# The end of the channel selection: last counting pass of batch 7 by signs on ScalarE, two batches summed there, W_base in eight buffers, its split placed by VectorE

### What does this kernel compute?

```python
# layer 1: x and ctx_4096 are (8, 256, 1024), k = 154 of C = 256 channels
cm = jnp.moveaxis(channel_map, 1, 2)                # channel_map = ctx_4096
_, topk_idx = jax.lax.top_k(cm, k)                  # per batch and position
mask = zeros.at[b_idx, l_idx, topk_idx].set(1.0)
crucial = moveaxis(mask) * xn                       # xn = layernorm(x)
subcrucial = (1 - moveaxis(mask)) * xn
c_max, c_avg = max(crucial, axis=1), mean(crucial, axis=1) * (C / k)
s_max, s_avg = max(subcrucial, axis=1), mean(subcrucial, axis=1) * (C / (C - k))
A_S1 = norm_active(conv1d(concat([c_max, c_avg]), conv_w))   # batch norm, relu, sigmoid
A_S2 = norm_active(conv1d(concat([s_max, s_avg]), conv_w))
x = x + crucial * A_S1 + subcrucial * A_S2
# layers 2 to 4 work on one token after the other; the last one holds
base_out = layernorm(x) @ W_base.T + b_base
```

### What does the change do?

For batch 7 the fourth steering writes `lower`, and ScalarE makes a fifth sign pass into `above` (`last_signs`); VectorE takes the rank from the sign sums and forms `shut` from the signs with a minimum (`put_away_by_signs`). `last_pass` runs for batches 0 to 6. The steps behind the loop's eighth are written out in VectorE's order: steering 2 of batch 7 before `nearest` of batch 6, steering 3 of batch 7 before `features` of batch 6. The sums of batches 6 and 7 are both made on ScalarE. W_base has eight places: the four buffers of the keys' input and the key buffers of batches 5 and 6, so the loads don't wait for the split. A semaphore `quiet`, raised by VectorE at four points, and `maps_scaled` say when GpSimd starts `normalise(7)` and its seven `base_lo_part` steps; the eighth is on VectorE, behind the batch norm's relu. `turn_weights(5)` on TensorE and `lo_of_up(5)` on VectorE move one place back in the tail, and the first half of the convolution no longer waits for `maps_scaled`. Left out of the diff: names of semaphores, and `part_sums` one batch smaller.

```diff
@@ -110,7 +110,8 @@
-        b_in = [keys[(B - 3) % 3][:, 4 * s:4 * s + 4, :].rearrange("p u c -> p (u c)") for s in range(2)]
+        key_rows = [[keys[(B - k) % 3][:, 4 * s:4 * s + 4, :].rearrange("p u c -> p (u c)") for s in range(2)] for k in (3, 2)]
+        b_in = [c_in[0][0][:, :], c_in[0][1][:, :], c_in[1][0][:, :], c_in[1][1][:, :]] + key_rows[0] + key_rows[1]
         b_hi_rows, b_lo_rows = ([halves(x_in[B % 2][h])[:, s, :] for s in range(2)] for h in range(2))
@@ -242,16 +247,17 @@
             def load_base(o):
-                if o >= 2:
-                    sp.wait_ge(b_lo, o - 1)
-                sp.dma_start(b_in[o % 2], W_base[o * P:(o + 1) * P, :]).then_inc(b_loaded[o % 2], 16)
+                sp.dma_start(b_in[o], W_base[o * P:(o + 1) * P, :]).then_inc(b_loaded[o // 2], 16)
...
             def turn_base_lo(o):
-                sp.wait_ge(b_lo, o + 1)
+                if o < DC - 1:
+                    sp.wait_ge(b_lo, o + 1)
+                else:
+                    sp.wait_ge(b_lo_last, 1)
                 sp.dma_start_transpose(base_lo[:, :, o * P:(o + 1) * P], b_lo_rows[o % 2]).then_inc(b_lo_turned[o % 2], 16)
@@ -274,19 +280,25 @@
                                      items[n][0][:, c]).then_inc(w_loaded[n], 16)
+            for j in range(2):
+                sp.wait_ge(c_turned, 4 * (B - 2 + j) + 4)
+                load_base(2 * j)
+                load_base(2 * j + 1)
             sp.wait_ge(masked, B - 2)
             sp.wait_ge(proven, B - 2)
-            load_base(0)
-            load_base(1)
+            load_base(4)
+            load_base(5)
             for o in range(DC):
                 turn_base_hi(o)
-                turn_base_lo(o)
-                if o + 2 < DC:
-                    load_base(o + 2)
-                if o == 3:
+                if o == 1:
+                    sp.wait_ge(masked, B - 1)
+                    sp.wait_ge(proven, B - 1)
+                    load_base(6)
+                    load_base(7)
                     sp.wait_ge(x_normed, CH * B)
...
                         sp.dma_start(v_c_in[h][:, :], ctx_in[0, h * P:(h + 1) * P, :]).then_inc(q_c_loaded[h], 16)
+                turn_base_lo(o)
             for turned in b_hi_turned + b_lo_turned:
@@ -344,14 +356,31 @@
             def base_hi_part(o):
-                act.wait_ge(b_loaded[o % 2], 16 * (o // 2) + 16)
+                act.wait_ge(b_loaded[o // 2], 48)
+                act.activation(b_in[o], b_in[o], ACT.Copy, scale=WS).then_inc(b_scaled, 1)
                 if o >= 2:
                     act.wait_ge(b_hi_turned[o % 2], 16 * (o // 2))
+                    act.wait_ge(b_lo, o - 1)
                 else:
                     act.wait_ge(x_normed, CH * (B - 1))
-                act.activation(b_in[o % 2], b_in[o % 2], ACT.Copy, scale=WS).then_inc(b_scaled, 1)
                 act.wait_ge(b_scaled, o + 1)
-                act.activation(b_hi_rows[o % 2], b_in[o % 2], ACT.Copy).then_inc(b_hi, 1)
+                act.activation(b_hi_rows[o % 2], b_in[o], ACT.Copy).then_inc(b_hi, 1)
+
+            def last_signs(b):
+
+                act.wait_ge(aimed[b % 2], 4 * (b // 2) + 5)
+                act.wait_ge(shut_ready, b)
+                for u in range(DC):
+                    last = act.activation(above[:, u, :], keys[b % 3][:, u, :], ACT.Sign,
+                                          bias=lower[b % 3][:, u:u + 1], accum_out=signs[b % 3][:, u:u + 1])
+                last.then_inc(counted[b % 2], 1)
+
+            def sum_chosen(b):
+                for u in range(DC):
+                    act.wait_ge(crucial_done, DC * b + u + 1)
+                    last = act.activation(compared[0][:, u, :], cruc[:, u, :], ACT.Copy,
+                                          accum_out=maps[:, 0, 1, b, 1 + u:2 + u])
+                last.then_inc(late_summed, 1)
@@ -359,35 +388,39 @@
                         count_pass(c, i)
-                    if (b, i) == (B, 2):
-                        for o in range(3):
-                            base_hi_part(o)
+                if real(b):
+                    sum_x_rows(b)
                 if real(b + 1):
...
                 if real(b):
-                    sum_x_rows(b)
+                    square_x_rows(b)
                 if real(b + 1):
                     copy_keys(b + 1, (2, 3))
-                if real(b):
-                    square_x_rows(b)
             copy_keys(0, range(4))
-            for b in range(B + 1):
+            for b in range(B):
                 step(b)
-            for o in range(3, 7):
-                base_hi_part(o)
+            last = B - 1
+            count_pass(last, 2)
+            base_hi_part(0)
+            base_hi_part(1)
+            count_pass(last, 3)
             hi_of_up(4)
+            last_signs(last)
             act.wait_ge(counted[0], 4 * (B // 2))
-            for u in range(DC):
-                act.wait_ge(crucial_done, DC * (B - 1) + u + 1)
-                last = act.activation(compared[0][:, u, :], cruc[:, u, :], ACT.Copy,
-                                      accum_out=maps[:, 0, 1, B - 1, 1 + u:2 + u])
-            last.then_inc(last_summed, 1)
-            base_hi_part(7)
+            base_hi_part(2)
+            base_hi_part(3)
+            sum_chosen(last - 1)
+            base_hi_part(4)
+            sum_chosen(last)
+            base_hi_part(5)
+            base_hi_part(6)
             act.wait_ge(c_turned, 4 * B)
+            act.wait_ge(b_lo, 2)
             for h in range(CH):
...
                 act.activation(v_hi[0][:, h, :], v_c_in[h][:, :], ACT.Copy).then_inc(v_hi_ready, 1)
+            base_hi_part(7)
             hi_of_up(5)
@@ -425,7 +458,10 @@
                     pool.wait_ge(x_summed, b)
-                    pool.wait_ge(shut_ready, b)
+                    if b < B - 1:
+                        pool.wait_ge(shut_ready, b)
+                    else:
+                        pool.wait_ge(quiet, 1)
                 else:
@@ -449,23 +485,27 @@
                     pool.wait_ge(b_lo_turned[o % 2], 16 * (o // 2))
-                pool.tensor_tensor(b_lo_rows[o % 2], b_in[o % 2], b_hi_rows[o % 2], ALU.subtract).then_inc(b_lo, 1)
+                pool.tensor_tensor(b_lo_rows[o % 2], b_in[o], b_hi_rows[o % 2], ALU.subtract).then_inc(b_lo, 1)
...
                     scale_and_shift(b - 1)
-                    if b == B:
-                        base_lo_part(0)
-                        base_lo_part(1)
                     normalise(b - 1)
-                    if b == B:
-                        base_lo_part(2)
-                if real(b - 2) and b - 2 < B - 1:
+                if real(b - 2) and b - 2 < B - 2:
                     gather(b - 2)
-            for o in range(3, DC):
-                base_lo_part(o)
+            pool.wait_ge(quiet, 2)
+            base_lo_part(0)
+            base_lo_part(1)
+            pool.wait_ge(quiet, 3)
+            base_lo_part(2)
+            pool.wait_ge(quiet, 4)
+            base_lo_part(3)
+            base_lo_part(4)
+            pool.wait_ge(maps_scaled, 2)
+            base_lo_part(5)
+            base_lo_part(6)
             pool.wait_ge(z_var, 1)
@@ -561,11 +601,11 @@
             pe.wait_ge(split, 4 * B)
-            turn_weights(5)
-            pe.wait_ge(maps_scaled, 2)
             pe.wait_ge(banded, 2)
...
             for ch in range(2):
+                if ch == 1:
+                    pe.wait_ge(maps_scaled, 2)
                 for moved, at in ((0, 256), (1, 128), (2, 0)):
@@ -575,6 +615,8 @@
                 pe.matmul(zsum_ps[:, 2 * n:2 * n + 2], ones[:, :], zs[:, :], start=True, stop=True).then_inc(z_done, 1)
+                if n == 0:
+                    turn_weights(5)
@@ -670,16 +712,13 @@
                     link(dve.tensor_tensor(go[j][:, :], go[j][:, :], bend[j][:, :], ALU.mult), between)
+                    dve.tensor_tensor(lower[j][:, :], lower[j][:, :], go[j][:, :], ALU.add).then_inc(aimed[b % 2], 1)
                     if i < 3:
-                        dve.tensor_tensor(lower[j][:, :], lower[j][:, :], go[j][:, :], ALU.add).then_inc(aimed[b % 2], 1)
                         hold(dve.reciprocal(back[j][:, :], o))
...
                             hold(dve.tensor_tensor(gain[j][:, :], gain[j][:, :], bend[j][:, :], ALU.mult))
-                    else:
-                        link(dve.scalar_tensor_tensor(level[:, :], lower[j][:, :], -1.0, go[j][:, :], ALU.mult,
-                                                      ALU.subtract))
                 for _ in between or ():
@@ -694,6 +733,14 @@
                                          ALU.add).then_inc(shut_ready, 1)
+                dve.wait_ge(shut_ready, b + 1)
+
+            def put_away_by_signs(b):
+
+                dve.wait_ge(counted[b % 2], 4 * (b // 2) + 5)
+                hold(dve.tensor_scalar(rank[:, :], signs[b % 3][:, :], -0.5, TOP - C / 2.0, ALU.mult, ALU.add))
```

(46 more changed lines are left out.)

### Where does the old version spend its time?

One profiled execution on the slowest core, in us unless ns is written; L12 is line 12 of the kernel. 1 busy time (PEld: TensorE's weight loads), 2 busy tenths in 40 slices (PEclk: granted clock), 3 DMA queues, 4 the chain that ended last, 5 costly groups with the idle time before them and its releaser, 6 DMA issues.

```text
span 655.9 us, 10393 instructions
## 1 busy us (share of the span) xinstructions
PE 497.9 (76%) x3202; PEld 341.1 (52%) x3202; DVE 498.9 (76%) x1561; ACT 407.8 (62%) x1022; POOL 218.6 (33%) x273
## 2 busy tenths in 40 slices
PE   4363665475356132677899999999999999999996
PEld 4363665475356121455466565666556655665542
DVE  2867979998899957788787877887787777666441
ACT  4999989999995276667546636554754545423210
POOL 1202624542455633134233422522432424222220
PEclk9656657765655665678999999999999999999999
DMA  8334273121018687658959578578496695674221
GB/s 298 124 129 93 69 161 131 45 86 65 6 62 192 166 156 193 160 129 172 166 108 217 142 157 182 141 173 188 125 195 166 121 183 110 126 133 94 67 55 41
DMA packets 182482, 87.36 MB, mean 133 GB/s; under 512 B 170752, under 2 KB 170752, under 8 KB 182416
## 3 DMA queue, kind: packets, MB, share of 16 engines
q1 hardware_dynamic: 182272, 86.09, 56.2%
q10 hardware_dynamic: 144, 0.52, 0.2%
HBM read 40.45 MB, written 8.39 MB: 74 GB/s over the span
## 4 chain that ended last, share of the span: by engine, by line
PE 44%; DVE 7%; SPq 4%; DMA 4%; ACT 1%; issue 1%; POOL 0%; DVEq 0%; ACTq 0%; POOLq 0%
PE pair_ps L939 29%; PE bank L939 7%; PE l_small L939 3%; PE q_small L939 2%; DVE resid L1660 2%; DVE turned_ps L1653 2%; PE turned_ps L1273 1%; SPq L1124 1%; SPq L1127 1%; SPq L1005 1%; DMA nf_hi<-nf_hr 1%; SPq L1001 1%; DMA nl_lo<-nl_lr 1%; DMA nq_lo<-nq_lr 1%; DMA nl_hi<-nl_hr 1%
## 5 line engine op out<-in xcount | busy, mean ns | idle before, releaser
L312 ACT ACTIVATE compared<-keys,lower 128x256 bf16<-128x256 f32 x256 | 125.9, 493 | 11.3 <-DVE lower L674 7.3
L939 PE MATMUL pair_ps<-base_hi,nf_hi 128*128 128x512 f16 x256 | 97.1, 379 | 2.6 <-DVE resid L1576 2.6
L939 PE MATMUL pair_ps<-base_hi,nf_lo 128*128 128x512 f16 x256 | 97.0, 379 | 0.0
L939 PE MATMUL pair_ps<-base_lo,nf_hi 128*128 128x512 f16 x256 | 97.0, 379 | 0.0
L524 PE MATMUL sums_ps<-ones,xn 128*128 128x1 f32 x256 | 55.7, 352 | 34.7 <-DVEq L812 23.8
L524 PEld LDWEIGHTS sums_ps<-ones,xn 128*128 128x128 f32 x256 | 55.2, 332 | 35.5 <-issue 24.5
L1202 POOL TENSOR_TENSOR resid<-resid,bias_bc 128x1024 f32<-128x1024 f32 x16 | 37.7, 2359 | 65.3 <-ACT turned_ps L992 65.3
L1450 ACT ACTIVATE gate<-mask,coef,dcoef 128x128 f32<-128x128 uint8 x120 | 47.6, 482 | 2.1 <-PE pair_ps L1314 2.1
L312 ACT ACTIVATION_READ_ACCUMULATOR compared<-keys,lower 128x1 f32 x256 | 47.8, 187 | 0.0
L530 PE MATMUL sums_ps<-n_good,ones 128*128 128x1 f32 x16 | 4.7, 363 | 55.0 <-DVE steps_down L727 34.2
L976 POOL TENSOR_SCALAR nf_ve<-nf_mv 128x1 f32<-128x1 f32 x16 | 3.6, 227 | 123.0 <-DVE nf_mv L971 122.9
(11 more groups left out here) (281 smaller groups left out, 1503.1 us busy)
## 6 DMA issues: line engine op xcount, KB each, us to landing
x_in<-in_x_dram SPq DMA_DIRECT2D x16, 512.0 KB, 4.3
x_in<-in_ctx_dram SPq DMA_DIRECT2D x16, 512.0 KB, 4.3
resid<-in_x_dram SPq DMA_DIRECT2D x16, 512.0 KB, 3.9
out_dram<-resid SPq DMA_DIRECT2D x16, 512.0 KB, 3.0
c_in<-in_ctx_dram SPq DMA_DIRECT2D x15, 512.0 KB, 6.3
keys<-in_L_ffn_W_base_dram SPq DMA_DIRECT2D x8, 512.0 KB, 4.4
c_in<-in_ctx_dram ACTq DMA_DIRECT2D x1, 512.0 KB, 4.7
cruc<-in_L_ffn_A_dram SPq DMA_DIRECT2D x1, 512.0 KB, 8.6
```

Of the source, the lines that this page charges most:

```text
L312: last = act.activation(compared[b % 2][:, u, :], keys[b % 3][:, u, :], ACT.Sign, bias=lower[b % 3][:, u:u + 1], accum_out=signs[b % 3][:, ...
L939: last = pe.matmul(acc, w, m, start=(first and n == 0), stop=(final and n == len(pairs) - 1))
```

### How fast was the old version?

| what | value |
|---|---|
| median of 3 runs | 661.08 us (659.44 to 661.61) |
| the profiled execution's own time | 657.75 us |
| its span in the profile | 655.9 us |
| VectorE busy, whole span | 498.9 us (76%) |
| TensorE busy, whole span | 497.9 us (76%) |
| ScalarE busy, whole span | 407.8 us (62%) |
| GpSimd busy, whole span | 218.6 us (33%) |
| granted TensorE clock from 200 to 260 us | 0.56 |

### What was expected?

VectorE's serial chain for batches 6 and 7, then ScalarE's sums and the coefficients, bound the kernel, W_base's transposes ending almost together. Cuts of about 14 us, not all arriving, left 7.5 us: 653.5 us, range 649.5 to 658.5 us.

### What happened to the run time?

The kernel now needs 1.3% less time.

The median after the change is 652.11 us (650.58 to 653.02, 4 runs) against 660.45 us (659.44 to 661.61, 4 runs) beside it: a ratio of 0.9873, 95% interval 0.9853 to 0.9894, faster by 8.4 us. The profiled execution took 651.51 us with a span of 649.7 us. The profiled execution before the change was a short one of its kernel (657.75 us), so the two spans differ by 6.2 us only.

The account below looks back on a forecast made before the run.

Parts of the forecast that it names:

- The last pass: Batch 7's last counting pass, 214.65 to 217.97 us, leaves VectorE's path: 3.3 us; the fifth sign pass hides on ScalarE.
- The stretched small operations: Pick, threshold move and rank on VectorE, stretched beside GpSimd's splits of W_base: 4.9 us, perhaps 2.5 us more on neighbours.
- The wait for ScalarE's sums: VectorE's wait before the sums goes, since they no longer stand behind a split of W_base: 3.79 us.
- The give-back: In the tail W_base ends last: eighth transpose issued at 237 to 238 us, landed near 241 us, leaving 7.5 us.
- The second block: The block after the tail, starting at 248.64 us before the change, is unchanged and should only shift.
- The strongest way to the other side: W_base's chain, two splits beside the tail, runs to 249 us or later: about 663 us; chance of slower 0.05.

### Why was the prediction right, and where its steps were off?

The prediction was 653.5 us with a range of 649.5 to 658.5 us, faster; the time came to 652.11 us, ratio 0.9873 (0.9853 to 0.9894), a gain of 8.4 us where 7.5 us were forecast. In the two traces the second block began 7.3 us earlier.

**The main cause is shown.** VectorE's serial chain at the end of the selection became shorter, because the last pass of batch 7 left it and because GpSimd's splits of W_base no longer run beside its small operations. With both parts undone together (the pass back on VectorE, and GpSimd's seven splits no longer waiting for VectorE's signals) the kernel took 658.62 us, ratio 0.9979 (0.9966 to 0.9993) to the old kernel. From the mask of batch 5 to that of batch 7 the chain took 50.5 us before, 40.2 us after, and 48.3 us with both undone; counted from the mask of batch 5 the second block then started 6.5 us later than after the change. The 0.2% that is left is the rest of the change, whose smaller parts (the new order of VectorE's steps, the sums of batch 6 on ScalarE, the eighth split on VectorE) had no runs of their own.

**The last pass, forecast at 3.3 us.** Right as a cut of VectorE's chain: with that pass back alone the chain was 3.3 us longer and the kernel took 653.50 us. It was not worth 3.3 us at the end: the second block started only 0.8 us later, since VectorE's wait for ScalarE in the tail fell from 3.48 to 0.36 us.

**The stretched small operations, forecast at 4.9 us and perhaps 2.5 us more.** Right. GpSimd's timeline before the change, then after it, has the splits (`x_in`) and the normalisation (`xn`):

```profile
195.44 4.20 POOL L452 TENSOR_TENSOR x_in<-keys,x_in 128x1024 f16<-128x1024 f32 x2 [1.83 <-ACT x_in L354]
199.63 2.43 POOL L433 TENSOR_SCALAR xn<-x_in,rstd_x,shift 128x1024 f32<-128x1024 f32 x2
205.30 2.16 POOL L452 TENSOR_TENSOR x_in<-keys,x_in 128x1024 f16<-128x1024 f32 x1 [3.25 <-ACT x_in L354]
...
217.24 6.32 POOL L452 TENSOR_TENSOR x_in<-keys,x_in 128x1024 f16<-128x1024 f32 x2
```

```profile
203.94 4.21 POOL L488 TENSOR_TENSOR x_in<-c_in,x_in 128x1024 f16<-128x1024 f32 x2 [5.49 <-DVEq L944]
212.04 2.13 POOL L488 TENSOR_TENSOR x_in<-c_in,x_in 128x1024 f16<-128x1024 f32 x1 [3.89 <-DVEq L948]
```

Before the change the pick ended at 199.71 us and the split beside it at 199.64 us, and the move of the threshold at 207.49 us with a split that ended at 207.46 us. After it the first three splits run beside VectorE's masking of x and its search for the eight largest, which aren't held. The chain between the two masks lost 10.3 us, so 7.0 us beside the last pass's 3.3 us. The pick went from 2.15 to 0.21 us, the move of the threshold from 1.98 to 0.17 us, the rank from 1.42 to 0.17 us. With GpSimd's splits no longer waiting for VectorE, the pick took 2.16 us again, ending with the split beside it, the chain grew by 4.4 us, and the kernel took 653.66 us. The rest of the 7.0 us isn't from those waits. Part of it may be the later start of the normalisation on GpSimd, which was kept in that run and not tried alone: before the change another pick took 1.04 us and the mask of batch 6 2.90 instead of 2.27 us beside it.

**The wait for ScalarE's sums, forecast at 3.79 us.** Right: the distance from the mask of batch 7 to the sums fell by 3.7 us. The eight places alone, in the old kernel, removed that wait too, and yet the kernel was slower, ratio 1.0025 (1.0009 to 1.0042): the step from the mask of batch 4 to that of batch 5 grew by 3.0 us, the chain to the mask of batch 7 by 1.2 us, and the tail by 1.4 us. No run shows what this term is worth alone at the end of the block.

**The give-back, forecast as an eighth transpose issued at 237 to 238 us and a second block near 241 us.** Right, with the mechanism named: it was issued at 237.82 us, and the block began at 241.38 us. From the sums to the second block the tail grew by 6.0 us, where the forecast gave back about 7 us. Of it 3.0 us lie ahead of the last small operation on the coefficients, where VectorE waited 3.48 us for up weights that ScalarE rounds behind the eighth part of W_base. The other 2.9 us lie behind it, where the block ends 3.6 us after the issue of the eighth transpose; before the change the last transpose was issued 6.0 us ahead of the end of the block. With the up weights rounded ahead of the eighth part on ScalarE the transpose was issued 2.6 us earlier counted from the mask of batch 5, and the kernel took 649.08 us (ratio 0.9849, 0.9809 to 0.9889). The prediction treated the terms as a sum less a fixed loss. The runs show them as two chains that end together: undone singly, the placed splits and the moved pass cost 2.7 and 0.8 us at the start of the second block, together 6.5 us. These costs are read from one trace of each kernel; the times of the single undoings, 653.66 and 653.50 us, aren't clear of that of the change.

**The second block, forecast to be unchanged.** Right within the spread: it took 408.3 us after the change and 407.2 us before, and 406.9 to 409.2 us over all traces.

**A step that was missing: the loads of W_base cost something.** The prediction gave the four early loads no price. Two of them are issued at 150.59 us and take about 7.0 us to land, the other two are issued at 167.35 us, and the step from the mask of batch 4 to that of batch 5 became 1.9 us longer, 25.25 instead of 23.37 us. VectorE's wait behind the branch there, for which the trace shows no releaser, went from 1.88 to 4.11 us. With the four loads moved behind the mask of batch 5 that wait was 2.43 us, the step 23.58 us, and the kernel took 649.80 us (ratio 0.9843, 0.9811 to 0.9875). By luck a second thing that the prediction didn't count offset part of it: the start of the selection came out 1.1 us shorter (the mask of batch 4 at 150.78 instead of 151.90 us). ScalarE's new order of x sums and key copies may be why, but no run had it alone, and over the six traces with that order this mask stands anywhere from 150.39 to 151.45 us. Either is small beside the stated range.

**The strongest way to the other side** was a chain of W_base that ends at 249 us or later. It didn't come: two splits did run beside the tail, but its end moved to 241.38 us. W_base's chain does bind the tail, though, and that is why undoing one part costs less at the end of the block than on VectorE's chain.

### What carries over to other kernels?

Where an operation of a known small size takes some microseconds, look for the other engine's instruction that ends at the same moment: here operations of 0.2 us were held until a split of 2.1 us ended, and starting the splits under operations that aren't held removed that without taking any work away. Cuts on a chain that ends together with another are not a sum: undo them singly and together, since slack hides each alone. Price an early load by what runs while it moves, not only by the wait it removes.

### What did the runs show of the hardware that was not expected?

Loads that no instruction was waiting for at that time lengthened VectorE's step by 1.9 to 3.0 us. In all six kernels with the four early loads, the change itself among them, the wait behind the branch after the mask of batch 4 was 4.11 to 4.86 us, against 1.88 us without them and 2.43 us with them moved. The same kind of wait, with no releaser shown, stood at 63 and 88 us in the kernel before, 3.34 and 3.33 us long.

Not only operations with two arrays from SBUF were held: the rank reads one array, and before the change it took 1.42 instead of 0.17 us and ended at 219.39 us, the split beside it at 219.32 us. And the hold goes both ways: with the waits of the splits removed, a split that began at 213.90 us, 0.65 us behind a VectorE operation of 2.29 us on two arrays, took 3.63 us instead of about 2.1 us.
